# A graph network kernel: edge slots without an edge cleared in the records by GpSimd

### What does this kernel compute?

```python
def gatv2(x, src, dst, Ws, bs, Wd, bd, attn):
    fs = (x @ Ws + bs).reshape(-1, H, D)
    fd = (x @ Wd + bd).reshape(-1, H, D)
    e = leaky_relu(fs[src] + fd[dst], 0.2)
    logits = einsum('ehd,hd->eh', e, attn)
    m = segment_max(logits, dst)
    ex = exp(logits - m[dst])
    alpha = ex / segment_sum(ex, dst)[dst]
    return elu(segment_sum(alpha[:, :, None] * fs[src], dst))

def graph_encoder(x, edge_index, edge_type, W_rel, W_root, b_rgcn, W_gcn, b_gcn):
    seg = edge_type * n + dst
    mean = segment_sum(x[src], seg) / maximum(segment_sum(ones, seg), 1.0)
    h1 = einsum('rni,rio->no', mean, W_rel) + x @ W_root + b_rgcn
    xw = h1 @ W_gcn
    dinv = rsqrt(segment_sum(ones, dst) + 1.0)
    out = segment_sum(xw[src] * (dinv[src] * dinv[dst])[:, None], dst)
    return out + xw * (dinv * dinv)[:, None] + b_gcn

h = gatv2(relu(layernorm(x)), ...)        # 8 heads, then + residual and layer norm
h = layer_norm(gatv2(h, ...))             # 1 head
x = x + h
return x + graph_encoder(relu(layernorm(x)), ...)
```

### What does the change do?

The source row and the relation key in a record are stored one higher, and row 0 of the gathered tables stands for "no edge". In the first attention GpSimd compares the slot numbers with the edges left and multiplies each record with the outcome, so that the slots without an edge hold zeros; SyncE saves these records, and the two later loops load them. Row 0 of the first table holds zeros and, in its logit columns, -1e30; the key 0 lies below every relation's first key. VectorE's own masks go in all three loops. Tables, index columns and key bases move by one row (those lines are left out below). In the second attention's denominator a multiply and an add become one operation.

```diff
@@ -98,11 +98,13 @@
-        marked_d = [dram(f"marked{k}_d", (RELS * NP, 1), F32) for k in range(MARKS)]
+        marked_d = [dram(f"marked{k}_d", (RELS * NP + P, 1), F32) for k in range(MARKS)]
         seen_d = dram("seen_d", (RELS, NP), F16)
         perm_d = dram("perm_d", (NP,), I32)
         h0_d = dram("h0_d", (NP, D), F32)
-        fs_d = dram("fs_d", (NP, W), F32)
+        fs_d = dram("fs_d", (1 + NP, W), F32)
         fd_d = dram("fd_d", (NP, W), F32)
...
@@ -297,8 +299,8 @@
                     v.link(dve.tensor_scalar(typi[:], typi[:], float(NP), None, ALU.mult))
-                    v.mark(dve.tensor_copy(recs[:, :, 0], srci[:]))
-                    v.link(dve.tensor_tensor(recs[:, :, 1], typi[:], srci[:], ALU.add))
+                    v.link(dve.tensor_scalar(recs[:, :, 0], srci[:], 1, None, ALU.add))
+                    v.link(dve.tensor_tensor(recs[:, :, 1], typi[:], recs[:, :, 0], ALU.add))
                     dve.sem_inc(recs_ready, 1)
...
@@ -601,6 +605,8 @@
                       .then_inc(w_in, 16)
+                    sp.wait_ge(none_ok, 2)
+                    sp.dma_start(fs_d[0:1, :], none[:]).then_inc(none_out, 16)
                     with sp.Fori(0, 4) as i:
...
@@ -611,10 +617,13 @@
                         sp.wait_ge(s, 16 * 5)
+                    sp.wait_ge(none_out, 16)
                 @block.gpsimd
                 def _(pool):
+                    pool.memset(none[:, 0:D], 0.0).then_inc(none_ok, 1)
+                    pool.memset(none[:, D:W], -BIG).then_inc(none_ok, 1)
                     with pool.Fori(0, PROJ_COLS // 20) as i:
...
@@ -760,29 +770,33 @@
-        def count_slots(pool, b):
-            pre = Steps(pool, b["pool_pre"])
-            pre.link(pool.iota(b["slot"][:], [[1, S]], base=0, channel_multiplier=0, allow_small_or_imprecise_dtypes=True))
-            pool.sem_inc(b["slot_ok"], 1)
         def turns_of(eng):
             return eng.value_load(ctl[0:1, C_TURNS:C_TURNS + 1], min_val=1, max_val=MAX_TURNS)
         def gather_edges(pool, b, table, used, between):
-            count_slots(pool, b)
             pre = Steps(pool, b["pool_step"])
-            pre.mark(pool.tensor_copy(b["next"][:], first_row[:]))
-            pre.mark(pool.memset(b["step"][:], 1))
+            pre.mark(pool.iota(b["slot"][:], [[1, S], [0, 2]], base=0, channel_multiplier=0, allow_small_or_imprecise_dtypes=True))
+            pre.mark(pool.tensor_copy(b["left"][:, :, 0], degr[:]))
+            pre.mark(pool.tensor_copy(b["left"][:, :, 1], first_row[:]))
+            pre.mark(pool.memset(b["step"][:, 0:1], -float(S)))
+            pre.mark(pool.memset(b["step"][:, 1:2], 1.0))
             pre.wait()
             table_rows = by_dst_d.rearrange("(r s) c -> r (s c)", s=S)
             def record(v, u, t):
-                v.mark(pool.tensor_copy(b["index"][u][:], b["next"][:, ds(t, 1)]))
-                v.wait()
-                v.mark(pool.tensor_tensor(b["next"][:, ds(t, 1)], b["next"][:, ds(t, 1)], b["step"][:], ALU.add))
+                left, now = b["left"][:, ds(t, 1), :].rearrange("p o c -> p (o c)"), b["now"][u]
+                v.link(pool.tensor_copy(now[:], left))
+                v.mark(pool.tensor_tensor(left, left, b["step"][:], ALU.add))
+                v.link(pool.tensor_copy(b["index"][u][:], now[:, 1:2]))
                 pool.indirect_dma_start(b["rec"][u][:], None, table_rows,
                                         bass.IndirectOffsetOnAxis(ap=b["index"][u][:], axis=0)).then_inc(b["rec_in"][u], 16)
+                v.mark(pool.tensor_scalar(b["edge"][u][:], b["slot"][:].rearrange("p s c -> p (s c)"), now[:, 0:1], None, ALU.is_lt))
+            def edges_only(u):
+                pool.tensor_tensor(b["rec"][u][:], b["rec"][u][:], b["edge"][u][:], ALU.mult).then_inc(b["edges_only"][u], 16)
...
@@ -790,9 +804,11 @@
                 pool.wait_ge(b["rec_in"][u], 16)
+                edges_only(u)
+                pool.wait_ge(b["edges_only"][u], 16)
                 rows_of(pool, b, u, table, 0, F32)
             between()
-            PER = 2
+            PER = 4
             turns = turns_of(pool)
...
@@ -808,10 +824,18 @@
                     pool.wait_ge(b["rec_in"][w % U], i * 16 + 16 * (w // U + 1))
+                    pool.sem_inc(b["posted"], 1)
+                    v.wait()
+                    edges_only(w % U)
+                    pool.wait_ge(b["edges_only"][w % U], i * 16 + 16 * (w // U + 1))
+                    pool.sem_inc(b["posted"], 1)
                     used.wait(pool, i, w - U)
                     pool.sem_inc(b["posted"], 1)
                     rows_of(pool, b, w % U, table, 0, F32)
                     assert v.n == PER * (u + 1), (v.n, PER)
+            pool.wait_ge(b["rec_in"][U - 2], turns * 16 + 16)
+            pool.sem_inc(b["posted"], 1)
+            edges_only(U - 2)
             end_rows(pool, b, turns)
...
@@ -819,11 +843,11 @@
                 for u in range(U):
-                    sp.wait_ge(b["rec_in"][u], i * 16 + 16)
+                    sp.wait_ge(b["edges_only"][u], i * 16 + 16)
                     sp.sem_inc(b["sp_posted"], 1)
                     sp.dma_start(groups_d[ds(i * U + u, 1)].rearrange("o p c -> p (o c)"), b["rec"][u][:]).then_inc(b["saved"][u], 16)
             for u in range(U - 1):
-                sp.wait_ge(b["rec_in"][u], turns * 16 + 16)
+                sp.wait_ge(b["edges_only"][u], turns * 16 + 16)
                 sp.sem_inc(b["sp_posted"], 1)
...
@@ -1117,11 +1137,7 @@
                             lin_ok.wait(dve, i, u)
-                            left = b["left"][:, ds(tile, 1)]
-                            v.link(dve.tensor_scalar(neg[:], b["slot"][:], left, -BIG, ALU.is_ge, ALU.mult))
-                            v.mark(dve.tensor_scalar(left, left, -float(S), None, ALU.add))
-                            v.link(dve.tensor_tensor(lg[:], dots[u][:], over(neg[:], 2, sh), ALU.add))
-                            v.link(dve.tensor_tensor(lg[:], lg[:], lin[u][:], ALU.add))
+                            v.link(dve.tensor_tensor(lg[:], dots[u][:], lin[u][:], ALU.add))
                             v.link(dve.tensor_reduce(mj[:], lg[:].rearrange("p s h -> p h s"), X, ALU.max))
...
@@ -1333,12 +1345,7 @@
                             ex_ok.wait(dve, i, u - 2)
-                            left = b["left"][:, ds(tile, 1)]
-                            v.mark(dve.tensor_scalar(val[0][:], b["slot"][:], left, None, ALU.is_lt))
-                            v.link(dve.tensor_scalar(neg[:], b["slot"][:], left, -BIG, ALU.is_ge, ALU.mult))
-                            v.mark(dve.tensor_scalar(left, left, -float(S), None, ALU.add))
-                            v.link(dve.tensor_tensor(lg[:], dots[k][:].rearrange("p s o -> p (s o)"), neg[:], ALU.add))
-                            v.link(dve.tensor_tensor(lg[:], lg[:], lin[k][:], ALU.add))
+                            v.link(dve.tensor_tensor(lg[:], dots[k][:].rearrange("p s o -> p (s o)"), lin[k][:], ALU.add))
                             v.link(dve.tensor_reduce(mj[:], lg[:], X, ALU.max))
...
@@ -1350,11 +1357,11 @@
-                            places = b["rec"][u][:].rearrange("p (s c) -> p s c", c=2)[:, :, 1]
-                            v.link(dve.tensor_tensor(place[:], places, val[0][:], ALU.mult))
+                            keys = b["rec"][u][:].rearrange("p (s c) -> p s c", c=2)[:, :, 1]
+                            sh = [P, S, RELS + 1]
+                            v.link(dve.tensor_tensor(ge[:], over(keys, 2, sh), over(relbase[:], 1, sh), ALU.is_ge))
                             dve.sem_inc(read.sem, 1)
-                            sh = [P, S, RELS + 1]
-                            v.link(dve.tensor_tensor(ge[:], over(place[:], 2, sh), over(relbase[:], 1, sh), ALU.is_ge))
                             into = of(cntge, tile)
...
@@ -1362,11 +1369,10 @@
                             den_ok.wait(dve, i, u - 1)
-                            v.mark(dve.tensor_reduce(dsum[:], pe_[k][:, 1:S + 1, 0], X, ALU.add))
+                            v.link(dve.tensor_reduce(dsum[:], pe_[k][:, 1:S + 1, 0], X, ALU.add))
                             d = den[:, ds(tile, 1), 0:1].rearrange("p o h -> p (o h)")
-                            v.mark(dve.tensor_tensor(d, d, pe_[k][:, 0, :], ALU.mult))
-                            v.wait()
-                            dve.tensor_tensor(d, d, dsum[:], ALU.add).then_inc(den_ok.sem, 1)
+                            dve.scalar_tensor_tensor(out=d, in0=d, scalar=pe_[k][:, 0, :], in1=dsum[:], op0=ALU.mult, op1=ALU.add)\
+                               .then_inc(den_ok.sem, 1)
                             assert v.n % PER == 0, v.n
...
@@ -2313,19 +2323,18 @@
                     dve.sem_inc(added.sem, U - 1)
-                    PER = 8
+                    PER = 4
                     pre = Steps(dve, dve_step)
                     pre.mark(dve.tensor_copy(identb[:], ident[:]))
-                    pre.mark(dve.tensor_copy(b["left"][:], degr[:]))
```

(73 more changed lines are left out.)

### What does the profiler show before the change?

How to read it: one execution, slowest core, us unless ns; L and a number is a source line. 1 busy time by engine, 2 the same in 40 slices (tenths; PEclk the granted TensorE clock), 3 DMA queues, 4 the chain that set the end, 5 groups by cost and what they waited for, 6 DMA issues and landing times. The chain is left out here.

```text
span 3501.7 us, 60647 instructions
## 1 busy us (share of the span) xinstructions
PE 2889.5 (83%) x13554; PEld 2154.3 (62%) x13555; DVE 2388.0 (68%) x5005; ACT 1688.9 (48%) x5352; POOL 1546.1 (44%) x1911
## 2 busy tenths in 40 slices
PE   0496788888879799999676999999999985667699
PEld 0253444444445455555344999999999984444599
DVE  5234789889867688888675555555555548888743
ACT  0011788888832122222243556655565556777400
POOL 2474544544436544444111555445454445444201
PEclk6698899999989899999787999999999998999899
DMA  1333433433431355555324777777777746666402
GB/s 36 110 91 113 150 117 122 128 118 121 126 121 43 104 159 156 158 161 154 121 95 161 244 245 243 247 237 240 238 236 231 223 151 222 193 193 198 130 24 70
DMA packets 174947, 545.49 MB, mean 156 GB/s; under 512 B 55330, under 2 KB 56342, under 8 KB 174721
## 3 DMA queue, kind: packets, MB, share of 16 engines
q0 software_dynamic: 82000, 370.33, 33.7%
q1 hardware_dynamic: 72594, 128.39, 11.8%
q10 hardware_dynamic: 20304, 46.21, 4.4%
HBM read 461.31 MB, written 83.80 MB: 156 GB/s over the span
## 5 line engine op out<-in xcount | busy, mean ns | idle before, releaser
L2150 PE MATMUL pO<-wh,gT 128*128 128x384 f32 x3264 | 867.6, 339 | 22.3 <-ACT gT L2101 20.4
L760 POOL DMA_INDIRECT row<-fs_d,rec x400 | 442.7, 1107 | 541.9 <-PE pA L1281 209.9
L2150 PEld LDWEIGHTS pO<-wh,gT 128*128 128x128 f32 x3264 | 594.8, 189 | 32.2 <-ACT gT L2101 29.5
L2150 PE MATMUL pO<-wl,gT 128*128 128x384 f32 x1632 | 547.5, 335 | 0.0
L2164 DVE TENSOR_SCALAR cntge<-pT 128x768 int32<-128x768 int32 x137 | 131.1, 957 | 430.1 <-ACT gT L2101 215.8
L981 ACT ACTIVATE sj<-sj 128x96 f32<-128x96 f32 x1176 | 313.0, 268 | 84.9 <-DVE sj L1100 84.9
L2150 PEld LDWEIGHTS pO<-wl,gT 128*128 128x128 f32 x1632 | 308.5, 189 | 0.0
L2101 ACT ACTIVATE gT<-cntge 128x256 fp32r<-128x256 f32 x822 | 294.3, 411 | 29.3 <-DVE cntge L2167 4.1
L1281 PE MATMUL pA<-row,share 128*128 128x384 f32 x768 | 267.1, 503 | 28.3 <-ACT share L1247 28.2
L1020 PE MATMUL pS<-row,ident 128*128 128x384 f32 x400 | 185.4, 548 | 122.5 <-DVE sj L1100 87.7
L760 POOL DMA_INDIRECT row<-y_d,rec x200 | 199.5, 997 | 191.4 <-PE pR L2296 138.1
(11 more groups left out here) (388 smaller groups left out, 6155.9 us busy)
## 6 DMA issues: line engine op xcount, KB each, us to landing
fdt<-in_L_gnn_W_rel_dram SPq DMA_DIRECT2D x170, 384.0 KB
startrow<-seen_d ACTq DMA_DIRECT2D x141, 320.0 KB
raw<-in_L_gnn_W_rel_dram SPq DMA_DIRECT2D x34, 384.0 KB
row<-fs_d,rec POOLq DMA_INDIRECT x400
kept_d<-fdt SPq DMA_DIRECT2D x10, 384.0 KB
kept<-kept_d SPq DMA_DIRECT2D x10, 384.0 KB
fs_d<-of SPq DMA_DIRECT2D x9, 388.0 KB
fd_d<-of SPq DMA_DIRECT2D x9, 388.0 KB, 2.8
```

Source lines behind the costliest of these rows:

```text
L760: pool.indirect_dma_start(b["row"][u][:, j, :].bitcast(words), None, table, bass.IndirectOffsetOnAxis(ap=b["rec"][u][:, 2 * j + field:2 * ...
L2150: last = pe.matmul(pO[:, q, 0:HALF], gT[:, c, half, :].bitcast(F32R), w[:, c, lo:up].bitcast(F32R), start=c == 0 and k == 0, stop=c == KC ...
```

### How fast was the old version?

| | us |
|---|---|
| median of 3 runs (lowest, highest) | 3535.09 (3530.76, 3537.14) |
| the profiled execution, its span | 3503.37, 3501.7 |
| busy in the span: TensorE, VectorE, ScalarE, GpSimd | 2889.5, 2388.0, 1688.9, 1546.1 |

### What did the forecast say?

VectorE was taken to limit the first attention and last gather stage, and to share the limit with TensorE in the second attention. 26 + 20 + 33 - 2 = 77 us off gave 3458 us, range 3430 to 3500 us.

### Did it help?

Faster: a run takes 3.0% less time than it did.

The changed kernel takes 3426.20 us (median; 3421.55 to 3429.12) beside 3532.93 us before: a ratio of 0.9698, 95% interval 0.9679 to 0.9716, or 106.7 us less. Forecast were 77 us less, with 3430 us as the lower end of the range. The change is faster, as forecast, by more than the range allowed. (A fourth run of the kernel before moved its median from 3535.09 to 3532.93 us.)

A forecast was written before the change was run, and what follows sets the result against it.

The forecast's parts named there:

- the second attention's gain: Second attention: five operations removed from VectorE, 0.9 us a group, 43 us; counted as 20 us for TensorE's limited free time.
- The first attention's term, 26 us: First attention: VectorE loses the masking, from the start of line 1121 to that of 1124, 0.55 us a group.
- The last stage's term, 33 us: Last gather stage: four operations removed from VectorE, estimated at 0.7 us a group, 34 us, counted as 33 us.
- The extra work on GpSimd: First attention: three small operations a group, about 2.5 us with waits, fit in GpSimd's 3.40 us idle before its gathers.
- The 2 us counted for setting up the zero row and the loop: Setting up the zero row and the start of the loop cost perhaps 2 us.
- The feared cost of one zero row: All three loops: many reads of the one zero row slow the gathers and eat the other gains; part of the slower case.
- that slower end, 3560 us: GpSimd's additions of 5 us a group or more delay first-attention gathers, costing 77 us, and zero-row reads slow gathers; slower: 0.09.

The follow-up runs named there:

- a second profile: The kernel before, with no edit, profiled a second time: a span of 3527.1 us, median time 3533.43 us.

### Why the time fell by more than predicted

**The main cause: VectorE no longer masks empty slots in the three loops.** With these masks (the small operations that compare the slot number with the edges left and blank the rest) put back in all three, and all else of the change kept, the kernel took 3532.3 us, against 3532.9 us before the change and 3426.2 us with it. Put back in one loop at a time, they cost 33.8 us in the first attention, 40.1 us in the second and 38.4 us in the last gather stage; the sum of 112.3 us is 6 us above the 106.1 us that all of them cost together, within the uncertainty of the medians.

**The step that failed: the second attention's gain was cut from 43 to 20 us.** The prediction priced the operations removed there at 43 us, and then kept 20, because TensorE was busy for 444 of 480 us, so that the two engines seemed to share the limit, and because part of TensorE's free time was put down to the turns of the loop (four groups each), as time that could not be won. The price was about right and the cut was wrong: with the masks back in this loop alone the kernel took 40.1 us more, and the loop itself 37 us. Two things were missed.

First, the pauses at the turns did not belong to TensorE. Before the change VectorE took 9.8 us for most groups and 11.3 us for every fourth, where by the code it reads the next turn's tile numbers, 10.2 us on the mean, while TensorE was busy for only 448.1 / 48 = 9.3 us a group. None of VectorE's waits of before in this loop names another engine ("issue" stands for a wait for nothing that the profile shows):

```profile
DVE val L1337 <- issue: 20.2, 34, 1.6
...
DVE top L1349 <- DVE ex L1346: 7.3, 47, 0.3
DVE ge L1357 <- DVE place_f L1354: 7.2, 47, 0.2
DVE leak L1315 <- issue: 5.1, 23, 0.5
```

So VectorE alone set the pace, and TensorE waited for it by way of ScalarE, which makes the group's weights. At 8.95 and 10.3 us VectorE now needs 9.3 us a group on the mean, the loop takes 452.7 / 48 = 9.4 us, 9.1 of them TensorE's work, and so VectorE gets ahead and its pauses are covered: against the run with the masks back in this loop TensorE's wait for the group's weights fell from 29.5 us to 3.1 us, and its free time from 39.1 to 14.6 us, 24.5 us less.

Second, TensorE's busy time was taken as fixed and fell as well, from 450.4 to 438.1 us. With the masks back, the granted clock fell to 0.50 (1.2 GHz for 2.4) in seven stretches of about 3.4 us in this loop, each at a pause of TensorE of 2.4 to 3.4 us, and matmuls of 486 ns ran up to 1002 ns long. The changed kernel's loop has one such fall, at its end, at its one pause of more than 2 us (4.8 us); the longest of these matmuls took 604 ns, and the mean granted clock rose from 0.98 to 0.99. That the pauses made the clock fall is read from their standing together, which is not without exception (in the first profile of the kernel before five of six such pauses had a fall); no run varied the pauses by themselves.

**The first attention's term, 26 us, was too small by 8 us.** It came from the stretch between the starts of two operations, 0.55 us a group. The first mask also started later behind the operation in front of it: VectorE stood idle 0.20 us ahead of it, and the whole way from the denominator to the new maximum fell by 0.62 us. (The mask's operand is a column that VectorE's queue has to work out first; that this is the reason is not shown.) From one addition to the running sum to the next, VectorE's median went from 12.65 to 11.96 us, 0.69 us, and the kernel lost 33.8 us when the masks came back, with the loop 34 us longer. What makes up the last 0.07 us a group was not traced.

**The last stage's term, 33 us, was about right (38.4 us), but not by its own reasoning alone.** The estimate was 0.7 us a group for four operations. The median group fell by less, from 8.27 us with the masks back to 7.62 us, which makes 31 us of the 39 us by which the loop fell; the rest was not split up. VectorE's waits ahead of the counts (19 of some 0.8 us with the masks, 9 without) and the first groups may hold it. The kernel before has a third loop of 384 us in one profile and 404 us in another, and the first group alone was 8.3 us in one and 17.6 us in the other. Why that group can be so long was not settled.

**The extra work on GpSimd costs nothing that shows, as predicted.** GpSimd got 61 us more of busy time over the kernel (1546.1 to 1607.2 us), 1.3 us a group, and hid it. Its waits ahead of the row gathers, in the first attention, were and are (line, total us, times, longest):

```profile
POOL row L760 <- PE pA L1045: 180.6, 35, 9.2
...
POOL row L760 <- issue: 95.9, 154, 6.1
```

```profile
POOL row L770 <- PE pA L1067: 95.0, 23, 6.4
...
POOL row L770 <- issue: 44.2, 144, 0.6
...
POOL row L770 <- POOL rec L799: 23.8, 25, 1.0
```

Together these waits fell from 276.5 to 163.0 us. Not all of that went to the clearing: with the masks back in this loop, and GpSimd clearing too, they were 196.9 us, so that the clearing took some 80 us, 1.7 us a group where 2.5 were estimated, and the shorter loop the rest. The reserve is smaller than it was taken for from the wait of one group (3.40 us): in 25 groups the gathers now wait, up to 1.0 us, for GpSimd's own clearing. VectorE's waits still name no gathered rows once the loop runs. The 2 us counted for setting up the zero row and the loop are shown by no run: clearing on GpSimd with the masks still on VectorE takes the time of the kernel before (ratio 0.9999, 0.9988 to 1.0010). A sixth operation was taken out of the second attention, where a multiply and an add became one; the prediction's count of five left it out, and by the same run it is worth nothing that shows.

**The feared cost of one zero row did not come.** With every operation kept but no record cleared, so that the empty slots read other rows, the kernel took 3423.5 us, the same within the intervals. The price of that slower end, 3560 us, did not follow from its own terms either: 77 us more with all gains gone would have been about 3614 us, and 3560 is what comes out with the gains of the other two loops kept.

**The terms together.** The second attention was 20 us too small, the first 8, the last stage 5, and the 2 us of cost did not show; less the 6 us by which the single prices exceed the joint one, that is the 29 us between 77 and 106. With the 43 us left uncut the same sum would have given 100 us.

**The base was also off.** The profile that the prediction read was of an execution some 30 us shorter than the timed runs. Of the 106.7 us only 78.4 show between that profile and the one after, so the forecast of 77 us would have looked right on the traces, by luck: most of it is a short third loop. Loop by loop a second profile gives gains of 32, 34 and 33 us.

### What carries over to other kernels?

Where two engines are both near the length of a loop by their busy time, look which of them ever waits for the other, and don't take the second one's idle time at the loop's turns for its own: ask which engine makes the pause, and whether it will get ahead once its work shrinks. Take the price of removed small operations from the whole way between two operations that stay (0.62 us here), not from the removed stretch alone (0.54 us). Before a profile carries a sum, hold its execution's time against the timed runs: 3503 against 3533 us was a sign that some stage had been caught short, here one loop by 20 us.

### What did the runs show of the hardware?

The same GpSimd operation of 128x8 elements, the comparison of slots, took from 0.31 to 1.59 us (minimum, median, maximum in ns, in the changed kernel):

```profile
L795 POOL TENSOR_SCALAR edge<-slot,now x51: 312/994/1590, 329.5 to 937.4; 128x8 int32<-128x8 f32 x51
```

Two of them in the timeline of the first attention, one beside two long additions on VectorE and one beside its small operations:

```profile
600.97 1.83 DVE L1101 TENSOR_TENSOR sj<-row,fdt 128x768 f32<-128x768 f32 x2 [0.30 <-issue]
601.29 1.59 POOL L795 TENSOR_SCALAR edge<-slot,now 128x8 int32<-128x8 f32 x1
...
613.27 0.31 POOL L795 TENSOR_SCALAR edge<-slot,now 128x8 int32<-128x8 f32 x1
613.45 0.17 DVE L1143 TENSOR_TENSOR mnew<-top,mj 128x8 f32<-128x8 f32 x1 [0.30 <-DVE mj L1141]
```

The first ends at 602.88 us, 0.08 us after VectorE's additions (602.80). VectorE's own additions took their usual 0.95 us each. So it is with all: the 34 of the 51 comparisons that took 0.98 us or more ended 0.08 to 0.17 us after a VectorE operation of 128x768 elements with two inputs in SBUF (the on-chip buffer), and the other 17 took 0.31 to 0.33 us, two of them beside an operation of the same length that had one input in PSUM, TensorE's output buffer. The Trainium skill, page "SBUF — State Buffer", section "SBUF: two separate sides", states that VectorE and GpSimd share a port pair by an exclusive lock, which a VectorE operation with two SBUF inputs, when it starts first, holds for its whole length against a GpSimd operation that reads SBUF. The ends at 602.80 and 602.88 us agree with that. In this kernel GpSimd's comparison thus took three times its shortest length at the median (0.99 us) and five times at most (1.59 us), by what VectorE ran beside it, and here it cost nothing that shows.
